# Cross-attention, dense block and eight experts on one core: a second normalisation moved, the routing probabilities spread on chip, three experts in halves

## The chip, the cores and the metric

One NeuronCore of a Trainium2 chip runs the whole program. The metric is device time in microseconds. Three executions of the kernel before took 2065.24, 2065.87 and 2073.77 us (median 2065.87).

## The reference

`x` is 2 batches of 2048 tokens with 512 features; the context has 2 batches of 154 tokens. A cross-attention layer with 16 heads and no softmax, a dense block (512 to 2048 to 512, exact gelu) and a layer of 8 experts follow each other, both with gated residuals.

```python
x = x + tanh(g_xattn) * xattn(_layernorm(x), ctx, ctx, ...)   # attention, then dense block
x = x + tanh(g_ffn) * ffn(_layernorm(x), Wg, W1, b1, W2, b2)  # the experts

# ffn:
logits = einsum('bsh,eh->bse', x, Wg)
Sm = swapaxes(softmax(logits, -1), 1, 2)
G, I = top_k(Sm, 256)                    # each expert takes the 256 best tokens of each batch
ex = take_along_axis(x[:, None], I[..., None], axis=2)
h1 = gelu(einsum('bekh,ehf->bekf', ex, W1) + b1)
out = einsum('bekf,efh->bekh', h1, W2) + b2
new_x = zeros_like(x).at[arange(b)[:, None, None], I].add(G[..., None] * out)
```

## The kernel before, in words

Every large matrix product is done in three fp16 passes: each operand is split into a high part and a remainder, and high*high, high*low and low*high are summed in PSUM. ScalarE makes the high part, VectorE the remainder.

The program is a prologue (context, keys and values folded into one matrix per head, weights split) and 18 stages. Stages 0 to 7 are dense: stage g runs the dense block for chunk g (4 tiles of 128 tokens). Stages 8 to 17 are the expert items of `ITEMS`: expert 0 on batch 0, expert 1 on batch 0, expert 0 on batch 1, expert 1 on batch 1 (256 tokens each, "half" items), then experts 2 to 7 on both batches at once (512 tokens, "full" items).

A stage has 32 slots. TensorE does a block of the up product (`hidden`, 12 matmuls into `ph`) in each even slot and a block of the down product (`down`, into `py`) in each odd one. `gelu` runs on ScalarE, `split_hidden` on VectorE makes the remainder in `sb_hreg`, and `down` waits for it. Everything else is an event that `phase_events(g)` puts into a slot; each engine walks the same table in order and does its part of every event. An event late on one engine holds all that stands behind it on that engine. The events that matter here:

- In dense stage g, for tile j of chunk g+1: `a` splits the normalised input and SP turns it into `sb_xT` by a DMA transpose; `B` and `C` are the two halves of the query product (24 matmuls together); VectorE then normalises the heads in a chain of small instructions and writes `sb_qreg`; `N` and `Q` prepare the next tile; `d` splits the query (VectorE line 1209) and SP transposes it into `sb_qreg` (line 739); `F` is the attention product on it (24 matmuls), followed by a chain on VectorE; `g` does the same for the normalised dense input.
- For chunk g-1, the second normalisation and the routing: `Y` takes the statistics of tile j (lines 1224, 1226), `y` makes the four deviations in a chain of 11 small instructions (lines 1230 and 1083 to 1090), `Z` writes the normalised tile (line 1238), which SP stores in DRAM; `H` transposes it on TensorE (line 1614), VectorE copies it (line 1401), `L` multiplies it by the gate weights (line 1701) and VectorE copies the logits.
- For batch b: `s1`, `ex`, `s2` are the softmax over experts; `pt` transposes the probabilities (line 1705), SP stores them in DRAM and reads them back 16 times (`spread`), so that each partition holds one expert's 2048 probabilities; `kc` and `k` are 8 steps of a search for the 256th largest value (a compare with count over 128x2048 on VectorE, line 1270, then one matmul over `sb_enough`, line 1708); `th`, `tt`, `cp` mark the tokens and their positions; `O` and `M` make an expert's list by one-hot rows and 32 small matmuls.
- For an item: `gather` fetches token rows from DRAM (GpSimd), `T` splits and transposes one tile of them (ScalarE line 1006, VectorE line 1220, SP line 758), `v` converts a weight group of 1 MB that SP loads (ScalarE 1040 and 1044, VectorE 1444 and 1447, into a ring of four groups in `sb_wq_wp`); `scatter` adds the scaled result into DRAM at the end of the stage.

`pa`, two banks of PSUM, is shared by all events on TensorE in turn: an event starts when VectorE has emptied the bank used two events earlier.

## Time and profile before

| | us |
|---|---|
| executions | 2065.24, 2065.87, 2073.77 |
| the profiled execution | 2062.52 |
| its span | 2060.8 |
| TensorE busy | 1852.2 (90%) |
| VectorE busy | 1210.5 (59%) |
| ScalarE busy | 657.2 (32%) |
| GpSimd busy | 406.9 (20%) |
| mean granted TensorE clock | 0.958 of full speed |

TensorE is the busiest engine from the first dense stage to the end, so the questions are where it waits, and where its clock is halved. A stage begins here at the start of its first `split_hidden` (line 1439): stage 1 at 338.4 us, stage 5 at 910.6, stage 6 at 1068.8, stage 7 at 1214.8, stage 8 at 1305.4 and stage 12 at 1533.3. A matmul's end in the trace is modelled: one of 512 columns is shown 0.379 us long while the next starts 0.216 us after it.

### The profile page before, as it was taken

How to read it: one execution, taken by the hardware profiler on the slowest of the kernel's cores; microseconds unless marked ns; L12 is line 12 of the kernel's file. 1: busy time of each engine (PE TensorE's matmuls, PEld its weight loads, DVE VectorE, ACT ScalarE, POOL GpSimd, SP SyncE). 2: the span in 40 equal slices, each digit the busy share in tenths (PEclk: the TensorE clock that was granted, in tenths of full speed). 3: DMA queues.
4: the chain of work that ended last, by engine and by line, in shares of the span. 5: the costliest groups of instructions: out<-in, count | busy, mean ns of one | idle time of the engine just before them, and what ended most of it. 6: DMA issues, size and time to landing. Idle time of an engine off the chain costs nothing.

```text
span 2060.8 us, 25002 instructions
## 1 busy us (share of the span) xinstructions
PE 1852.2 (90%) x9366; PEld 899.2 (44%) x9366; DVE 1210.5 (59%) x2763; ACT 657.2 (32%) x987; POOL 406.9 (20%) x311
## 2 busy tenths in 40 slices
PE   4966898999999998988998999968989999999995
PEld 2432343444444444434444445635644444444442
DVE  7756767566756666656666666555464554645441
ACT  3212333222222222222222234423344444444441
POOL 3222222221312212212212200011210303203012
PEclk9988999999999999999999999989999999999998
DMA  6102432222232222241222144433274545545441
GB/s 211 54 11 87 102 82 57 57 56 52 49 76 66 57 62 42 51 73 42 46 57 47 35 141 167 131 50 98 58 189 130 134 121 153 137 146 139 122 122 21
DMA packets 248805, 181.79 MB, mean 88 GB/s; under 512 B 157602, under 2 KB 205106, under 8 KB 248430
## 3 DMA queue, kind: packets, MB, share of 16 engines
q1 hardware_dynamic: 241518, 163.42, 30.1%
q0 software_dynamic: 7168, 16.78, 4.5%
q8 instruction: 75, 1.23, 0.2%
q14 instruction: 44, 0.36, 0.1%
HBM read 115.02 MB, written 27.39 MB: 69 GB/s over the span
## 4 chain that ended last, share of the span: by engine, by line
PE 63%; DVE 26%; DMA 3%; ACT 3%; issue 3%; POOL 1%; SPq 1%; POOLq 0%; ACTq 0%; DVEq 0%
PE ph L1621 25%; PE py L1656 22%; PE pa L1621 11%; DVE sb_hreg L1439 3%; DVE sb_qreg L1126 2%; DVE sb_nwt L1088 2%; DVE sb_nwt L1086 2%; PE pa L1701 1%; DVE sb_nwt L1117 1%; DVE sb_qb_xh L1162 1%; DVE sb_nwt L1090 1%; DMA sb_arena<-sb_xT 1%; DVE sb_nwt L1193 1%; DVE sb_wp L1209 1%; DVE sb_arena L1180 1%
## 5 line engine op out<-in xcount | busy, mean ns | idle before, releaser
L1439 DVE SCALAR_TENSOR_TENSOR sb_hreg<-sb_hreg 128x512 f16<-128x512 f32 (+1 forms) x288 | 210.8, 732 | 489.2 <-ACT sb_hreg L1029 488.3
L1621 PE MATMUL ph<-sb_arena,sb_w 128*128 128x512 f16 (+1 forms) x1920 | 424.6, 375 | 15.7 <-DVE sb_w L1101 7.3
L1656 PE MATMUL py<-sb_w,sb_hreg 128*128 128x512 f16 x1728 | 402.5, 382 | 8.8 <-DVE sb_hreg L1439 8.7
L1656 PE MATMUL py<-sb_wq_wp,sb_hreg 128*128 128x512 f16 x1344 | 312.0, 381 | 12.4 <-DVE sb_hreg L1439 12.3
L1621 PE MATMUL ph<-sb_arena,sb_wq_wp 128*128 128x512 f16 (+1 forms) x1536 | 312.0, 354 | 0.0
L1621 PEld LDWEIGHTS ph<-sb_arena,sb_w 128*128 128x128 f16 x1920 | 195.0, 103 | 220.6 <-issue 41.2
L1656 PEld LDWEIGHTS py<-sb_w,sb_hreg 128*128 128x128 f16 x1728 | 168.8, 99 | 205.4 <-DVE sb_hreg L1439 14.0
L1024 ACT ACTIVATE sb_hreg<-ph,sb_b1m 128x512 f32<-128x512 f32 (+1 forms) x160 | 96.2, 601 | 407.4 <-PE ph L1621 406.3
L1020 ACT ACTIVATE sb_hreg<-ph,sb_b1d 128x512 f32<-128x512 f32 x128 | 87.8, 686 | 429.9 <-PE ph L1621 429.9
L1621 PEld LDWEIGHTS ph<-sb_arena,sb_wq_wp 128*128 128x128 f16 x1536 | 151.0, 99 | 147.1 <-issue 1.1
L1656 PEld LDWEIGHTS py<-sb_wq_wp,sb_hreg 128*128 128x128 f16 x1344 | 129.9, 98 | 166.4 <-DVE sb_hreg L1439 16.9
L1621 PE MATMUL pa<-sb_wq_wp,sb_xT 128*128 128x512 f16 x768 | 174.7, 385 | 11.4 <-DMA sb_xT<-sb_wp 8.1
L1029 ACT ACTIVATE sb_hreg<-sb_hreg 128x512 f16<-128x512 f32 (+1 forms) x288 | 167.7, 582 | 9.2
L893 POOL TENSOR_TENSOR sb_arena<-sb_arena,sb_gs 128x512 f32<-128x512 f32 x32 | 45.4, 1420 | 581.1 <-DVE sb_arena L1469 581.1
L1621 PE MATMUL pa<-sb_wq_wp,sb_qreg 128*128 128x512 f16 x672 | 149.6, 379 | 2.7 <-DMA sb_qreg<-sb_wp 2.7
L856 POOL TENSOR_TENSOR sb_arena<-sb_arena,sb_rows 128x512 f32<-128x512 f32 x32 | 40.5, 1266 | 504.2 <-DVE sb_arena L1180 504.2
L969 ACT ACTIVATE sb_sq<-pa 128x512 f32<-128x512 f32 x64 | 38.2, 597 | 286.3 <-PE pa L1621 217.1
L1621 PEld LDWEIGHTS pa<-sb_wq_wp,sb_xT 128*128 128x128 f16 x768 | 75.8, 99 | 107.4 <-issue 20.5
L844 POOL TENSOR_TENSOR sb_qb_xh<-sb_qb_xh,sb_rows 128x512 f32<-128x512 f32 x32 | 51.9, 1623 | 284.3 <-DVE sb_qb_xh L1167 284.3
L1621 PEld LDWEIGHTS pa<-sb_wq_wp,sb_qreg 128*128 128x128 f16 x672 | 65.6, 98 | 82.4 <-issue 3.9
L1176 DVE SCALAR_TENSOR_TENSOR sb_qb_xh<-pa,sb_qb_xh 128x512 f32<-128x512 f32 x28 | 19.4, 691 | 116.1 <-PE pa L1621 116.1
L1444 DVE SCALAR_TENSOR_TENSOR sb_wq_wp<-sb_wp,sb_wq_wp 128x1024 f16<-128x1024 f32 x60 | 79.9, 1332 | 9.4 <-ACT sb_wq_wp L1040 9.4
(223 smaller groups left out, 1841.8 us busy)
## 6 DMA issues: line engine op xcount, KB each, us to landing
sb_wp<-in_L_ffn_W_dram SPq DMA_DIRECT2D x136, 512.0 KB, 4.4
sb_xin<-in_x_dram SPq DMA_DIRECT2D x32, 256.0 KB, 2.6
out_dram<-sb_arena SPq DMA_DIRECT2D x32, 256.0 KB, 2.7
z_scratch<-sb_z SPq DMA_DIRECT2D x30, 256.0 KB, 2.0
sb_z<-in_L_xattn_w_dram SPq DMA_DIRECT2D x22, 256.0 KB, 3.1
sb_zT<-in_L_xattn_w_dram SPq DMA_DIRECT2D x10, 256.0 KB, 3.3
sb_rows<-in_L_ffn_b_dram SPq DMA_DIRECT2D x10, 256.0 KB, 4.8
sb_arena<-in_L_xattn_wk_dram SPq DMA_DIRECT2D x4, 512.0 KB, 7.5
```

What stands on the lines that cost most here:

```text
L844: ch(pool.tensor_tensor(xh, xh, g1r, ALU.mult))
L893: ch(pool.tensor_tensor(y, y, gs[:, e, at:at + 1].broadcast_to([P, D]), ALU.mult))
L1020: act.activation(gf[:, s % 2, :], ph[:, s % 2, :], ACT.Gelu, bias=b1d[:, s:s + 1], scale=QK_BACK).then_inc(gelu_done, 1)
L1024: act.activation(gf[:, s % 2, 0:N], ph[:, s % 2, 0:N], ACT.Gelu_apprx_tanh, bias=bias, scale=QK_BACK).then_inc(gelu_done, 1)
L1029: act.activation(hT[:, s % 2, 0, 0:N], gf[:, s % 2, 0:N], ACT.Copy, scale=HS).then_inc(h_high, 1)
L1086: ch(TT(w, y, y, ALU.mult))
L1088: ch(STT(w, w, -0.5, a, ALU.mult, ALU.mult))
L1126: TT(dst[h].rearrange("p (h d) -> p h d", d=HD), src[h].rearrange("p (h d) -> p h d", d=HD), nwt[:, 1, 8 * h:8 * h + 8].unsqueeze(2).broad ...
L1439: STT(hT[:, i, 1, 0:N], gf[:, i, 0:N], HS, hT[:, i, 0, 0:N], ALU.mult, ALU.subtract).then_inc(h_split, 1)
L1444: STT(lo, raw_up(n), WS, hi, ALU.mult, ALU.subtract).then_inc(mw_lo, 1)
L1621: x = mm(out, lhs(a, k), rhs(b, k), start=(k == 0 and i == 0), stop=(k == n - 1 and i == 2))
L1656: x = mm(py[:, q, :], hT[:, s % 2, a, j * P:(j + 1) * P], w_of(b), start=(s == 0 and i == 0), stop=(s == FT - 1 and i == 2))
```

## The change

Four things are changed in the table of events, and one in the engines' code.

1. In dense stages (g from 1 to 7) the statistics `Y` stand in slots 0 to 3 instead of all in slot 1, `y` in slot 4 instead of 3, and the `Z`, `H`, `L` of the four tiles move back: `Z` to 6, 12, 17, 23 (from 3, 8, 14, 19), `H` to 10, 16, 21, 26 (from 5, 10, 16, 21), `L` two slots behind its `H` instead of one.
2. The probabilities are spread without DRAM: GpSimd writes them into `rep`, 16 copies side by side (`px`, 4 copies of 128x512), TensorE transposes that in 4 events of 4 transposes each (`pt`), and VectorE copies each bank back into `rep`. SP's store and 16 loads are gone.
3. The search of batch 0 begins in stage 5 instead of late in stage 4, with its compares outside the slots of `F`; that of batch 1 takes a step every 6 slots instead of every 3 and lasts into the third expert stage.
4. Expert 2 is done in two half items. There are 19 stages: expert 0, 1, 2 on batch 0, expert 2, 0, 1 on batch 1, then experts 3 to 7 in full. 76 weight groups are converted instead of 68; the lists of expert 2, batch 0, are made in stage 7.

```diff
-ITEMS = [(0, (0,)), (1, (0,)), (0, (1,)), (1, (1,))] + [(e, (0, 1)) for e in range(2, 8)]
+HALVES = 6
+HALF_DENSE = 4
+ITEMS = [(0, (0,)), (1, (0,)), (2, (0,)), (2, (1,)), (0, (1,)), (1, (1,))] + [(e, (0, 1)) for e in range(3, 8)]
-ROUTE = (5, 10, 16, 21)
+ROUTE = (10, 16, 21, 26)
...
     for m in range(4, 8):
-        use[DENSE + 1, m] = load(1, m, DENSE + 1, (5, 9, 13, 20)[m - 4])
-        use[DENSE + 3, m] = use[DENSE + 1, m]
+        load(1, m, DENSE + 1, (5, 9, 13, 17)[m - 4], 1)
+    for m in range(8):
+        load(2, m, DENSE + (1 if m < 3 else 2), (21, 25, 29, 1, 5, 9, 13, 17)[m], 2, *((3,) if m >= 4 else ()))
     for m in range(4):
-        use[DENSE + 3, m] = load(1, m, DENSE + 3, 4 * (m + 2))
+        load(2, m, DENSE + 3, (5, 9, 13, 17)[m], 3)
+    for m in range(8):
+        load(1, m, DENSE + (3 if m < 3 else 4 if m == 3 else 5), (21, 25, 29, 1, 5, 9, 13, 17)[m], 5)
...
     if 1 <= g < DENSE:
-        put(1, *[("Y", g - 1, j) for j in range(4)])
-        put(3, ("y", g - 1))
         for j in range(4):
-            put(ROUTE[j] - 2, ("Z", g - 1, j))
+            put(j, ("Y", g - 1, j))
+        put(4, ("y", g - 1))
+        for j in range(4):
+            put((6, 12, 17, 23)[j], ("Z", g - 1, j))
             put(ROUTE[j], ("H", g - 1, j))
-            put(ROUTE[j] + 1, ("L", g - 1, j))
+            put(ROUTE[j] + 2, ("L", g - 1, j))
+    if g == HALF_DENSE + 1:
+        put(1, ("s1", 0), ("ex", 0), ("s2", 0), ("px", 0))
+        for n in range(4):
+            put((4, 9, 15, 20)[n], ("pt", 0, n))
...
-        put(12, ("L", 7, 3), ("s1", 1), ("ex", 1), ("s2", 1))
-        put(14, ("pt", 1))
+        put(12, ("L", 7, 3))
+        put(14, ("s1", 1), ("ex", 1), ("s2", 1), ("px", 1))
+        for n in range(4):
+            put(19 + n, ("pt", 1, n))
     for k in range(STEPS):
-        for s, name in ((20 + 3 * k, "kc"), (22 + 3 * k, "k")):
+        for s, name in ((22 + 6 * k, "kc"), (26 + 6 * k, "k")):
...
+    if i == 1:
+        put(0, ("gather", 2))
+        put(12, ("T", 2, 0))
+        put(14, ("T", 2, 1))
...
+            def widen(b):
+                pool.wait_ge(tk_prob, b + 1)
...
+                for n in range(4):
+                    pool.tensor_copy(rep[b][:, 512 * n:512 * n + 512].rearrange("p (t c e) -> p t c e", t=4, c=P // E),
+                                     prob_of(b)[:, 4 * n:4 * n + 4, :].unsqueeze(2).broadcast_to([P, 4, P // E, E])
+                                     ).then_inc(tk_wide, 1)
...
-                    pe.wait_ge(tk_prob, i[0] + 1)
-                    tr(out[:, 0:P], prob_of(i[0]).rearrange("p t e -> p (t e)"), ident[:, :]).then_inc(pe_aux, 1)
+                    pe.wait_ge(tk_wide, 4 * i[0] + i[1] + 1)
+                    for n in range(4):
+                        at = (4 * i[1] + n) * P
+                        x = tr(out[:, n * P:(n + 1) * P], rep[i[0]][:, at:at + P], ident[:, :])
+                    x.then_inc(pe_aux, 1)
```

TensorE at the start of dense stage 1, before: the query product on `sb_xT`, then blocks on `py` and `ph`, the first `H` and `L`, and `F` on `sb_qreg`.

```order
L1621 MATMUL pa<-sb_wq_wp,sb_xT 128x512 x24
L1656 MATMUL py<-sb_w,sb_hreg 128x512 x12
L1621 MATMUL ph<-sb_arena,sb_w 128x512 x12
L1656 MATMUL py<-sb_w,sb_hreg 128x512 x12
L1614 MATMUL pa<-sb_ident,sb_z 128x128 x4
L1621 MATMUL ph<-sb_arena,sb_w 128x512 x12
L1701 MATMUL pa<-sb_wgT,sb_zT 128x8 x4
L1656 MATMUL py<-sb_w,sb_hreg 128x512 x12
L1621 MATMUL pa<-sb_wq_wp,sb_qreg 128x512 x24
L1621 MATMUL pa<-sb_wq_wp,sb_xT 128x512 x24
```

The same place after the change (the lines are 16 higher):

```order
L1637 MATMUL pa<-sb_wq_wp,sb_xT 128x512 x24
L1672 MATMUL py<-sb_w,sb_hreg 128x512 x12
L1637 MATMUL ph<-sb_arena,sb_w 128x512 x12
L1672 MATMUL py<-sb_w,sb_hreg 128x512 x12
L1637 MATMUL ph<-sb_arena,sb_w 128x512 x12
L1672 MATMUL py<-sb_w,sb_hreg 128x512 x12
L1637 MATMUL pa<-sb_wq_wp,sb_qreg 128x512 x24
L1637 MATMUL pa<-sb_wq_wp,sb_xT 128x512 x24
L1637 MATMUL ph<-sb_arena,sb_w 128x512 x12
L1672 MATMUL py<-sb_w,sb_hreg 128x512 x12
L1637 MATMUL ph<-sb_arena,sb_w 128x512 x12
L1630 MATMUL pa<-sb_ident,sb_z 128x128 x4
```

The first `H` and `L` no longer stand ahead of `F`; five blocks are left between the query product and `F`, and `H` follows two blocks behind.

VectorE at the same place, before, from the preparation of the next tile (lines 1167, 1162) through the chain of deviations to the split of the query (line 1209):

```order
L1167 TENSOR_SCALAR sb_qb_xh<-sb_xin,sb_mv,sb_stat 128x512
L1162 TENSOR_SCALAR sb_qb_xh<-sb_xin,sb_mv,sb_stat 128x512
L1230 TENSOR_SCALAR sb_nwt<-sb_mv 128x4
...
L1090 SCALAR_TENSOR_TENSOR sb_stat<-sb_nwt 128x4
L1238 TENSOR_SCALAR sb_z<-sb_arena,sb_mv,sb_stat 128x512
L1439 SCALAR_TENSOR_TENSOR sb_hreg<-sb_hreg 128x512
L1209 TENSOR_TENSOR sb_wp<-sb_qreg,sb_wp 128x1024
L1401 COPY sb_zT<-pa 128x512
L1203 TENSOR_TENSOR sb_wp<-sb_qb_xh,sb_wp 128x512
```

The same after the change:

```order
L1187 TENSOR_SCALAR sb_qb_xh<-sb_xin,sb_mv,sb_stat 128x512
L1182 TENSOR_SCALAR sb_qb_xh<-sb_xin,sb_mv,sb_stat 128x512
L1244 BN_STATS sb_st<-sb_arena 128x6
L1246 BN_AGGR sb_mv<-sb_st 128x2
L1455 SCALAR_TENSOR_TENSOR sb_hreg<-sb_hreg 128x512
L1250 TENSOR_SCALAR sb_nwt<-sb_mv 128x4
...
L1110 SCALAR_TENSOR_TENSOR sb_stat<-sb_nwt 128x4
L1229 TENSOR_TENSOR sb_wp<-sb_qreg,sb_wp 128x1024
L1223 TENSOR_TENSOR sb_wp<-sb_qb_xh,sb_wp 128x512
L1455 SCALAR_TENSOR_TENSOR sb_hreg<-sb_hreg 128x512
L1258 TENSOR_SCALAR sb_z<-sb_arena,sb_mv,sb_stat 128x512
```

`Z` has moved behind the query's split, but the chain of deviations still stands ahead of it, now with one pair of statistics and a split of the hidden part as well.

VectorE in stage 9 (expert 1, batch 0), before: two compares of the search (line 1270) and a conversion of a weight group (lines 1444, 1447).

```order
L1270 TENSOR_SCALAR sb_qb_xh,sb_count<-sb_rows,sb_bits 128x2048
L1273 TENSOR_SCALAR sb_enough<-sb_count 128x1
L1439 SCALAR_TENSOR_TENSOR sb_hreg<-sb_hreg 128x256
L1290 TENSOR_SCALAR sb_bits<-pa 128x1
L1293 TENSOR_TENSOR sb_bits<-sb_bits 128x1
L1296 TENSOR_TENSOR sb_bits<-sb_bits,sb_steps 128x1
L1270 TENSOR_SCALAR sb_qb_xh,sb_count<-sb_rows,sb_bits 128x2048
L1273 TENSOR_SCALAR sb_enough<-sb_count 128x1
L1444 SCALAR_TENSOR_TENSOR sb_wq_wp<-sb_wp,sb_wq_wp 128x1024
L1447 SCALAR_TENSOR_TENSOR sb_wq_wp<-sb_wp,sb_wq_wp 128x1024
L1439 SCALAR_TENSOR_TENSOR sb_hreg<-sb_hreg 128x256
```

In stage 9 after the change: a compare (line 1290), conversions (lines 1460, 1463), a tile of gathered tokens (line 1240).

```order
L1455 SCALAR_TENSOR_TENSOR sb_hreg<-sb_hreg 128x256
L1290 TENSOR_SCALAR sb_qb_xh,sb_count<-sb_rows,sb_bits 128x2048
L1293 TENSOR_SCALAR sb_enough<-sb_count 128x1
L1460 SCALAR_TENSOR_TENSOR sb_wq_wp<-sb_wp,sb_wq_wp 128x1024
L1463 SCALAR_TENSOR_TENSOR sb_wq_wp<-sb_wp,sb_wq_wp 128x1024
L1455 SCALAR_TENSOR_TENSOR sb_hreg<-sb_hreg 128x256 x2
L1306 TENSOR_SCALAR sb_bits<-pa 128x1
L1309 TENSOR_TENSOR sb_bits<-sb_bits 128x1
L1312 TENSOR_TENSOR sb_bits<-sb_bits,sb_steps 128x1
L1240 SCALAR_TENSOR_TENSOR sb_xT<-sb_xin,sb_xT 128x512
L1460 SCALAR_TENSOR_TENSOR sb_wq_wp<-sb_wp,sb_wq_wp 128x1024
L1463 SCALAR_TENSOR_TENSOR sb_wq_wp<-sb_wp,sb_wq_wp 128x1024
```

One compare now stands where two stood, and between two compares come two weight groups and a token tile where one group or none did.

## Rows read from the trace of the kernel before

**Rows 1.** The page, chain that ended last, shares by engine and by line
```profile
PE 63%; DVE 26%; DMA 3%; ACT 3%; issue 3%; POOL 1%; SPq 1%; POOLq 0%; ACTq 0%; DVEq 0%
```

**Rows 2.** Waits of TensorE: who, for whom, us, times, longest
```profile
PE pa L1614 <- DVE sb_z L1238: 36.8, 16, 4.0
...
PE pa L1708 <- DVE sb_enough L1273: 18.8, 5, 13.7
PE pa L1701 <- DVE sb_zT L1401: 17.4, 11, 2.0
...
PE pa L1621 <- DMA sb_xT<-sb_wp: 8.1, 2, 7.2
```

**Rows 3.** Windows: dense stages 1 to 4, 5, 6; length, busy by engine, PEclk, DMA, GB/s
```profile
338.40:910.60 572.20, 536.02 (x2497) 250.71 (x2497) 360.27 (x889) 140.82 (x212) 133.45 (x97) 0.97 0.26 56
910.60:1068.80 158.20, 138.65 (x628) 63.53 (x628) 98.62 (x246) 34.27 (x53) 33.39 (x25) 0.94 0.28 55
1068.80:1214.80 146.00, 134.18 (x624) 62.69 (x625) 91.22 (x210) 33.44 (x52) 30.91 (x23) 0.96 0.26 57
```

**Rows 4.** Timeline in dense stage 3; start, us, engine, line, [idle before]
```profile
639.12 2.75 PE L1656 MATMUL py<-sb_w,sb_hreg 128*128 128x512 f16 x12
...
639.62 1.51 POOL L844 TENSOR_TENSOR sb_qb_xh<-sb_qb_xh,sb_rows 128x512 f32<-128x512 f32 x1 [9.22 <-DVE sb_qb_xh L1167]
639.91 1.24 DVE L1230 TENSOR_SCALAR sb_nwt<-sb_mv 128x4 f32<-128x4 f32 x1
...
645.13 0.55 DVE L1238 TENSOR_SCALAR sb_z<-sb_arena,sb_mv,sb_stat 128x512 f32<-128x512 f32 x1
...
645.82 1.09 PE L1614 MATMUL pa<-sb_ident,sb_z 128*128 128x128 f32 x4 [3.95 <-DVE sb_z L1238]
646.20 1.22 DVE L1209 TENSOR_TENSOR sb_wp<-sb_qreg,sb_wp 128x1024 f16<-128x1024 f32 x1
...
646.70 4.93 PE L1621 MATMUL ph<-sb_arena,sb_w 128*128 128x512 f16 x12
...
647.44 1.63 SPq L739 DMA_TRANSPOSE sb_qreg<-sb_wp  x1
...
654.87 5.34 PE L1621 MATMUL pa<-sb_wq_wp,sb_qreg 128*128 128x512 f16 x24
...
677.85 1.34 PE L1701 MATMUL pa<-sb_wgT,sb_zT 128*128 128x8 f32 x8 [1.66 <-DVE sb_zT L1401]
```

**Rows 5.** Timeline in dense stage 0, the same place
```profile
225.18 5.34 PE L1621 MATMUL pa<-sb_wq_wp,sb_qreg 128*128 128x512 f16 x24 [2.73 <-DMA sb_qreg<-sb_wp]
```

**Rows 6.** Line 739, transposes of the query parts on SP's queue
```profile
DMA to landing us min/median/max: 4.2/4.3/5.9
```

**Rows 7.** Windows: the first five expert stages, 8 to 12
```profile
1305.40:1373.50 68.10, 51.08 (x340) 33.99 (x341) 33.00 (x83) 18.17 (x36) 0.82 (x1) 0.87 0.36 82
1373.50:1431.70 58.20, 47.87 (x355) 31.27 (x353) 36.98 (x88) 22.64 (x43) 11.07 (x10) 0.92 0.41 108
1431.70:1477.20 45.50, 45.32 (x391) 31.22 (x390) 20.66 (x83) 15.29 (x34) 3.66 (x4) 0.99 0.18 36
1477.20:1533.30 56.10, 47.95 (x351) 30.04 (x350) 31.70 (x77) 27.89 (x48) 10.92 (x10) 0.94 0.60 156
1533.30:1619.10 85.80, 84.57 (x450) 39.03 (x448) 43.70 (x82) 38.28 (x52) 9.80 (x10) 1.00 0.50 138
```

**Rows 8.** Timeline in stages 8 and 11
```profile
1352.45 2.35 DVE L1270 TENSOR_SCALAR_CACHE_REDUCE sb_qb_xh<-sb_rows,sb_steps 128x2048 uint8<-128x2048 f32 x1 [12.16 <-DMA sb_rows<-prob_scratch]
...
1504.54 0.63 ACT L1006 ACTIVATE sb_xT<-sb_xin 128x512 f16<-128x512 f32 x1 [4.61 <-DMA sb_arena<-sb_xT]
...
1510.12 2.31 PE L1656 MATMUL py<-sb_wq_wp,sb_hreg 128*128 128x512 f16 x5 [5.68 <-DVE sb_hreg L1439]
```

**Rows 9.** Lines, VectorE: remainders of an expert weight group
```profile
L1444 DVE SCALAR_TENSOR_TENSOR sb_wq_wp<-sb_wp,sb_wq_wp 128x1024 f16<-128x1024 f32 x60 | 79.9, 1332 | 9.4 <-ACT sb_wq_wp L1040 9.4
...
L1447 DVE SCALAR_TENSOR_TENSOR sb_wq_wp<-sb_wp,sb_wq_wp 128x1024 f16<-128x1024 f32 x60 | 73.1, 1218 | 0.0
```

More of the change, by code:

```diff
@@ L119, in conversions, with load @@
     at[DENSE, 3] = [11]
-    use = {(DENSE, m): order.index((0, m, None)) for m in range(GROUPS)}
-    use.update({(DENSE + 2, m): order.index((0, m, None)) for m in range(GROUPS)})
+    use = {(DENSE + i, m): order.index((0, m, None)) for i in (0, 4) for m in range(GROUPS)}
     use.update({(DENSE + 1, m): order.index((1, m, m)) for m in range(4)})
     ring = 4
-    def load(e, m, g, slot):
+    def load(e, m, g, slot, *used):
         nonlocal ring
@@ L155, in put, with lists @@
         at[p] += events
+    def lists(e, b, p):
+        for n in range(4):
+            put(p + n, ("O", e, b, n))
+        put(p + 6, ("M", e, b))
     if g == DENSE - 1:
@@ L172, in phase_events @@
                 put(b + off, (name, g + 1, j))
-                if g in (5, 6) and name == "F":
-                    put(b + off, ("kc", 0, 4 * (g - 5) + j))
-                    put((12, 17, 23, 28)[j], ("k", 0, 4 * (g - 5) + j))
             if j == 0 and g:
@@ L185, in phase_events @@
         put(29, ("s", g + 2), ("N", g + 2, 0))
-        pass
-    if g == 4:
-        put(26, ("s1", 0), ("ex", 0), ("s2", 0))
-        put(28, ("pt", 0))
     if g == DENSE - 1:
-        for n in range(4):
-            put(9 + n, ("O", 0, 0, n))
-            put(14 + n, ("O", 1, 0, n))
-        put(14, ("M", 0, 0), ("gather", 0))
-        put(19, ("M", 1, 0), ("gather", 1))
+        lists(0, 0, 9)
+        lists(1, 0, 14)
+        lists(2, 0, 20)
+        put(15, ("gather", 0))
+        put(20, ("gather", 1))
         for n, p in enumerate((23, 24, 27, 28)):
@@ L239, in phase_events @@
                 put(13 + 3 * q, ("T", i + 1, q))
-        if i >= 3 and i + 2 < len(ITEMS):
-            e = ITEMS[i + 2][0]
+        if i + 2 < len(ITEMS):
             for b in range(2):
-                for n in range(4):
-                    put(16 + 8 * b + n, ("O", e, b, n))
-                put(24 + 4 * b, ("M", e, b))
+                lists(ITEMS[i + 2][0], b, 15 + 9 * b)
     for p in range(SLOTS):
@@ L541, in build @@
         tk_prob = sem("topk_prob")
-        s_pst = [sem(f"topk_stored{b}") for b in range(B)]
-        s_rep = [sem(f"topk_spread{b}") for b in range(B)]
+        tk_wide = sem("topk_widened")
         tk_cnt = sem("topk_counts")
@@ L908, in event @@
                     gather(*i)
+                elif name == "px":
+                    widen(*i)
             pool.wait_ge(s_crow, 2)
```

96 lines of the change are left out of this document (48 added, 48 removed).

## The prediction

> **What bounds the kernel.** I read the chain that ended last first: TensorE holds 63% of it and VectorE 26% [rows 1]. TensorE is the bound, and a good quarter of the chain is TensorE standing behind VectorE. The list of TensorE's waits says where: 16 waits of 36.8 us for the normalised tile `sb_z` and 11 of 17.4 us for its transposed copy `sb_zT`, both in the second normalisation of the dense stages; 5 of 18.8 us for the search (`sb_enough`), one of them 13.7 us; 2 of 8.1 us for `sb_xT`, one of 7.2 us [rows 2]. Then the windows by stage: dense stages 1 to 4 take 572.2 us (143 each), stage 5 takes 158.2 and stage 6 takes 146.0, at a granted clock of 0.97, 0.94 and 0.96 of full speed [rows 3]. The clock has two levels, 2.4 and 1.2 GHz, so a mean of 0.97 is 6% of the time at the lower one. Last, the timeline of one dense stage, for what stands behind each wait [rows 4].
>
> **Dense stages, what goes.** Stages 1 to 6 hold nearly all of the 36.8 + 17.4 = 54.2 us of waits for `sb_z` and `sb_zT`; I count 54. `H` gets four or more slots behind its `Z`, and `L` two blocks behind its `H`. A block of 12 matmuls takes 5.34 - 2.75 = 2.59 us (24 against 12, [rows 4]), so `L` has 5.2 us after `H`; it had 2.6 and waited 1.66 more [rows 4], which is 4.3 with the transposes' tail. Covered, by about 0.9 us.
> The halved clock: 1 - clock, doubled, by length is 34 us of stages 1 to 4, 19 of stage 5 and 12 of stage 6 at 1.2 GHz [rows 3]; half of the 65 us, 32, is lost where TensorE works. Part lies inside the waits and costs nothing more; I take 26. The first block after the wait for `sb_z` took 4.93 us, not 2.75 [rows 4]: the clock was at the lower level there, after TensorE had stood 3.95 us.
> Stage 5's wait of 7.2 us for `sb_xT` [rows 2] is a transpose on SP's queue behind the 17 transfers of the spread; they are gone. 7.
>
> **Dense stages, what comes.** The step that I distrust is `F` of tile 0. `H` and `L` stood ahead of it and now do not. TensorE issued the block at 639.12, was ready for `H` at 645.82 - 3.95 = 641.9 and had two blocks and `L` left before `F`. Now the two blocks run at once, and TensorE is at `F` at 641.7 + 2 x 2.59 = 646.9. `F` needs the transposed query. VectorE finished its split at 646.20 + 1.22 = 647.4, SP issued the transpose at 647.44 [rows 4], and it lands 4.3 us after issue (median of 28, [rows 6]). In the changed order the chain of deviations still stands ahead of that split; only `Z` (0.55 us) has gone, and one tile's statistics have come. Its first small instruction took 1.24 us while GpSimd was in its 1.51 us multiply [rows 4], so part of the chain is held up by GpSimd, and work put before it costs less than its own length. I take 647.0 for the split's end, 651.3 for landing: a wait of 4.4 us. Bounds: 2.5 if the chain runs clear of GpSimd, 5.5 if all that was added adds up. Stage 0, with no `H` and `L` at all, shows this very wait, 2.73 us, with no chain ahead [rows 5]. So 6 x 4.3 = 26 us come back, and after each the clock may fall as after the 3.95 us wait: 4.93 - 2.75 = 2.2 us each, 13 in all (0 to 26).
> The other tiles have no chain between `C` and `d`, and their `F` keeps its distance: 0, at worst 1 us each for tile 2, whose `F` is also five slots behind.
> `px`, 4 GpSimd copies of 128x512, is in no row. From below the 0.55 us of VectorE's `Z` (2.2 us for four), from above 1.51 us of a GpSimd multiply of that shape (6.0); the latter is the nearer row, so 6.0. It runs in slot 1 of stage 5 ahead of `Q`, and VectorE's small instructions meet it. Cost 0 to 6, taken as 2, since VectorE waits for `C` in that stretch anyway.
> The Trainium skill, SBUF: State Buffer, section on the shared port pair, says that GpSimd and VectorE take this pair as an exclusive lock for a whole instruction and the other fully blocks. The trace agrees (1.24 us against 1.51). By it alone all 6 us would be lost, and the sum would be 4 us worse.
> `pt`: four transposes took 0.88 us from 645.82 to 646.70 at the low clock [rows 4], so 0.45 at full; 16 are 1.8 us per batch. The compares moved away from `F` cost nothing: VectorE is busy 98.6 of 158.2 us and waits for `F` in between.
> Dense sum: -54 - 26 - 7 + 26 + 13 + 2 + 2 = -44 us.
>
> **Stages 7 and 8.** Stage 7 gets one list more (32 small matmuls, about 1 us, which stages 10 and after lose). +1.
> Stage 8 takes 68.1 us at clock 0.87 [rows 7]. VectorE sat 12.16 us until the read-back of the probabilities landed [rows 8], TensorE 13.7 us behind it [rows 2]. That goes; `px` starts in slot 14 and each of its copies (1.5 us) is hardly slower than a slot (1.3 us), so `pt` in slots 19 to 22 waits 0 to 2 us. Of the other waits for `sb_enough` (18.8 - 13.7 = 5.1 us) some 2 us are here, and 0.13 x 68.1 x 2 = 18 us at half clock less the 11 or so within the wait leave 3 us. 68.1 - 13.7 - 2 - 3 + 2 = 51.
>
> **Halves.** The other stages before take 58.2, 45.5, 56.1, and 85.8 the full one that is cut up: 313.7 with stage 8 [rows 7]. A half is not dearer than half a full item in matmuls: stage 10, with three lists in it and no conversions, takes 45.5; half of 85.8 is 42.9. What makes a half long is VectorE and the transposes. A weight group costs VectorE 1.33 + 1.22 = 2.55 us [rows 9] and a compare 2.35 [rows 8].
> Stage 9: VectorE was busy 37.0 us [rows 7] with four groups and four compares; with seven groups and five compares it is 37 + 7.7 + 2.4, less the marks and one list (about 4): 43, as much as TensorE's own 43. A few pair-ups of compare and group overrun: 48.5.
> Stage 10: three lists, search's end and five groups: 20.7 + 12.8 + 2.4 + 5 = 41 us of VectorE against 47 of TensorE: 50.5.
> Stage 11: seven groups, and two token tiles two slots apart (2.6 us). In stage 11 before, ScalarE waited 4.61 us for the previous tile's transpose, and TensorE 5.68 us in turn [rows 8]; there, three slots apart and behind a weight load. I take 3 us: 46.
> Stage 12: two lists, nothing loaded but one group: 45. Stage 13: six groups, two lists, four tiles: 48.
> Sum of six: 51 + 48.5 + 50.5 + 46 + 45 + 48 = 289, against 313.7: -25. The eight extra groups (8 x 2.55 = 20 us of VectorE) are in it, hidden by TensorE except as counted. The five full items keep their time.
>
> **The sum.** -44 + 1 - 25 = -68 on the profiled execution's 2062.5: 1994.5. The median of the runs is 3.4 us above that execution, so 1998.
>
> **Rivals.**
> *The waits go and nothing takes their place.* The split of the query is early enough. Then 26 + 13 + 2 us more are won: 1957. For it: before, `F` of tile 0 starts in stage 3 without a wait of its own [rows 4]. Against it: that start is 8 us later than TensorE would now come, and rows 5. 0.16.
> *The halves run as long as the old ones.* Mean of the four before: 57.0. Six at 57 are 342, 53 more than my sum: 2051. For it: the same transposes behind weight loads, closer together. Against: the read-back's 13.7 us alone are 3.4 of that mean. 0.13.
> *Slower.* Token tiles stand two slots apart, each transpose queued behind a 1 MB group on SP; ScalarE waits for it ahead of its gelu, VectorE for ScalarE, TensorE for VectorE. It decides where a half lasts 289 + 68 = 357 / 6 = 59.5 us. At 5.7 us with the clock's fall (8 in all) for each of two tiles a half costs 42.9 + 16 and 7 for VectorE, 66: 396, or 2105. For it: rows 8. Against: in stage 10 two tiles two slots apart cost nothing (45.5). 0.05.
> *It does not do what it says.* A GpSimd copy through the broadcast view is many times 1.5 us and the search starts late as before: stage 8 stays at 65 and stage 5 at 150, about 2020. 0.04.
>
> **Chances and range.** The forecast, with 1970 to 2028 for its own bounds (the wait at `F` from 2.5 to 5.5 with and without the clock's fall is -24 to +20, the halves 8 us either way), has 0.62. What a measurement of this kernel can tell from no change is about 0.5%, 10 us. Faster by more: 0.62 + 0.16 + 0.04 and 0.11 of the 0.13, 0.93. Slower: 0.05. Same: 0.02. The range that leaves 2 in 10 out goes from just below the first rival to 2040: 1950 to 2040.
>
> **What would show it.** Right: no wait of TensorE for `sb_z` or `sb_zT` in stages 1 to 6; in each, one wait of 2.5 to 5.5 us ahead of `F` of tile 0, put down to the transpose into `sb_qreg`, and dense stages of 136 to 139 us; stage 5 near 142; no 13.7 us before the first search matmul; six halves of 45 to 51 us. Wrong: dense stages of 131 us (nothing came at `F`), or halves above 55 us with ScalarE waiting for the transpose of `sb_xT`.

## The result and the profile after

The changed kernel took 1993.92 us (median of 4 runs, 1990.86 to 1994.75); in the same comparison the kernel before took 2066.18 us (2065.24 to 2073.77). The ratio is 0.964, with a 95% interval of 0.9615 to 0.9665: 72 us faster. The forecast was 1998 us.

| | before | after |
|---|---|---|
| median of the runs, us | 2066.18 | 1993.92 |
| span of the profiled execution | 2060.8 | 1992.7 |
| TensorE busy | 1852.2 | 1829.1 |
| VectorE busy | 1210.5 | 1241.7 |
| GpSimd busy | 406.9 | 417.3 |
| mean granted clock | 0.958 | 0.974 |

First the chain that ended last, of the kernel after, to hold against [rows 1]:

```profile
PE 67%; DVE 20%; DMA 5%; ACT 3%; issue 2%; POOL 1%; SPq 0%; POOLq 0%; ACTq 0%; DVEq 0%
```

TensorE's share has risen and VectorE's has fallen, but DMA holds 5% instead of 3%: something that is transposed by DMA has come onto the path. TensorE's list of waits, after (engine, tile, line, for whom: us in total, times, longest), names it:

```profile
PE pa L1637 <- DMA sb_qreg<-sb_wp: 30.3, 10, 4.9
...
PE pa L1637 <- DMA sb_xT<-sb_wp: 6.5, 6, 1.3
PE pa L1637 <- issue: 5.3, 2, 4.5
```

Of [rows 2], `sb_z` (36.8 us) and `sb_zT` (17.4 us) are gone, and so is `sb_enough` (18.8 us). In their place stands the transposed query: 30.3 us (2.7 of them in stage 0, which had this wait before too, [rows 5]), and one such wait of 4.5 us more that the list books as "issue". The windows of the dense stages 1 to 4, 5 and 6 and of stage 7, after (stretch, length, busy by engine with counts, granted clock, DMA share, GB/s), answer to [rows 3]:

```profile
338.60:892.90 554.30, 527.32 (x2494) 248.37 (x2495) 356.02 (x882) 137.46 (x208) 135.44 (x97) 0.98 0.25 58
892.90:1035.60 142.70, 134.68 (x645) 63.84 (x643) 99.49 (x244) 38.29 (x57) 36.67 (x29) 0.99 0.23 52
1035.60:1174.50 138.90, 130.72 (x626) 61.67 (x627) 99.66 (x223) 33.16 (x51) 29.19 (x22) 0.99 0.24 57
1174.50:1265.20 90.70, 90.32 (x567) 47.16 (x564) 65.63 (x157) 45.61 (x60) 4.63 (x4) 1.00 0.55 169
```

So stages 1 to 4 gave 17.9 us, stage 5 gave 15.5 and stage 6 gave 7.1. The six half items and the first full one, after, in the same columns, answer to [rows 7]:

```profile
1265.20:1316.20 51.00, 49.36 (x352) 34.63 (x353) 29.23 (x71) 18.55 (x37) 2.86 (x5) 1.00 0.26 87
1316.20:1364.00 47.80, 43.24 (x297) 28.22 (x295) 41.93 (x68) 28.27 (x49) 8.47 (x7) 1.00 0.62 167
1364.00:1414.60 50.60, 46.22 (x417) 31.64 (x418) 39.01 (x115) 24.67 (x44) 8.12 (x7) 1.00 0.57 166
1414.60:1458.10 43.50, 42.52 (x291) 27.90 (x289) 25.59 (x34) 27.96 (x48) 10.10 (x9) 1.00 0.67 194
1458.10:1504.40 46.30, 43.69 (x353) 29.52 (x352) 21.86 (x66) 17.17 (x36) 12.90 (x9) 1.00 0.39 103
1504.40:1552.00 47.60, 45.82 (x351) 28.95 (x350) 33.26 (x76) 27.52 (x48) 5.33 (x5) 1.00 0.62 153
1552.00:1636.60 84.60, 84.60 (x450) 39.30 (x449) 42.14 (x82) 38.29 (x53) 11.13 (x10) 1.00 0.51 145
```

The six halves sum to 286.8 us where four halves and a full item took 313.7, and no stage among them is below full clock any more; before, stages 8, 9 and 11 stood at 0.87, 0.92 and 0.94 [rows 7]. The whole account of the span: -40.5 in the dense stages 1 to 6, -26.9 in the halves, +0.2 in stage 7 (90.73 against 90.53 us, from the starts of its first `split_hidden`), -1.0 in the first of the five full items that are left (84.6 against 85.6 us): -68.2, where the spans differ by 68.1 us.

What stands behind the new wait is read in the timeline of dense stage 3, after, at the place of [rows 4] (start, us, engine, line, operation, idle time before it and who ended it):

```profile
635.12 1.59 POOL L852 TENSOR_TENSOR sb_qb_xh<-sb_qb_xh,sb_rows 128x512 f32<-128x512 f32 x1
635.51 1.23 DVE L1250 TENSOR_SCALAR sb_nwt<-sb_mv 128x4 f32<-128x4 f32 x1
...
636.77 1.19 DVE L1103 TENSOR_SCALAR sb_nwt<-sb_nwt 128x4 int32<-128x4 int32 x1
...
639.77 1.22 DVE L1229 TENSOR_TENSOR sb_wp<-sb_qreg,sb_wp 128x1024 f16<-128x1024 f32 x1
...
641.02 1.71 SPq L757 DMA_TRANSPOSE sb_qreg<-sb_wp  x1
...
645.45 8.17 PE L1637 MATMUL pa<-sb_wq_wp,sb_qreg 128*128 128x512 f16 x24 [4.48 <-issue]
```

TensorE was at `F` at 645.45 - 4.48 = 640.97, the split of the query ended at 639.77 + 1.22 = 640.99, the transpose was issued at 641.02 and `F` started 4.43 us later. The chain of deviations `y` stands right ahead of the split and lasts from 635.51 to 639.77, 4.3 us, because two of its instructions take 1.2 us each beside one of GpSimd's, where their like take 0.16. And the 24 matmuls of `F` take 8.17 us where 24 took 5.34 [rows 4]: TensorE's clock is at 1.2 GHz after the wait. Two windows of that place, after, show it (the granted clock is the third number from the end):

```profile
641.00:645.00 4.00, 0.00 (x0) 0.00 (x0) 1.66 (x3) 0.00 (x0) 0.00 (x0) 0.92 0.78 147
645.00:649.00 4.00, 3.56 (x9) 1.31 (x10) 0.00 (x0) 0.00 (x0) 0.00 (x0) 0.50 0.44 115
```

### The profile page after: what moved, and what is told of

Read it like the earlier page. It is cut to its first block, busy times and chain, and to the rows that moved or that the text cites. A ratio compares the mean times of both kernels' runs of the same rounds, so it can differ in the third digit from the quotient of the medians.

```text
span 1992.7 us, 25593 instructions
## 1 busy us (share of the span) xinstructions
PE 1829.1 (92%) x9588; PEld 912.1 (46%) x9588; DVE 1241.7 (62%) x2801; ACT 679.0 (34%) x1035; POOL 417.3 (21%) x319
## 3 DMA queue, kind: packets, MB, share of 16 engines
q8 instruction: 77, 1.26, 0.3%
## 4 chain that ended last, share of the span: by engine, by line
PE 67%; DVE 20%; DMA 5%; ACT 3%; issue 2%; POOL 1%; SPq 0%; POOLq 0%; ACTq 0%; DVEq 0%
PE ph L1637 25%; PE py L1672 24%; PE pa L1637 13%; DMA sb_qreg<-sb_wp 2%; DVE sb_hreg L1455 2%; DMA sb_arena<-sb_xT 2%; DVE sb_qreg L1146 1%; DVE sb_nwt L1137 1%; PE pa L1717 1%; DMA sb_xT<-sb_wp 1%; DVE sb_wp L1229 1%; DVE sb_nwt L1108 1%; DVE sb_nwt L1106 1%; DVE sb_nwt L1110 1%; PE py L1637 1%
## 5 line engine op out<-in xcount | busy, mean ns | idle before, releaser
L1637 PE MATMUL ph<-sb_arena,sb_w 128*128 128x512 f16 (+1 forms) x1920 | 402.8, 361 | 8.8 <-DVE sb_w L1121 7.4
L1672 PE MATMUL py<-sb_w,sb_hreg 128*128 128x512 f16 x1728 | 398.0, 379 | 8.4 <-DVE sb_hreg L1455 7.9
L1672 PE MATMUL py<-sb_wq_wp,sb_hreg 128*128 128x512 f16 x1344 | 313.5, 379 | 14.8 <-DVE sb_hreg L1455 14.7
L1637 PEld LDWEIGHTS ph<-sb_arena,sb_w 128*128 128x128 f16 x1920 | 188.0, 99 | 200.3 <-issue 17.9
L1637 PEld LDWEIGHTS ph<-sb_arena,sb_wq_wp 128*128 128x128 f16 x1728 | 168.5, 98 | 133.2
L1044 ACT ACTIVATE sb_hreg<-ph,sb_b1m 128x256 f32<-128x256 f32 (+1 forms) x176 | 100.0, 568 | 354.4 <-PE ph L1637 354.4
L1637 PE MATMUL pa<-sb_wq_wp,sb_qreg 128*128 128x512 f16 x672 | 160.9, 399 | 35.7 <-DMA sb_qreg<-sb_wp 30.3
L862 POOL TENSOR_TENSOR sb_arena<-sb_arena,sb_rows 128x512 f32<-128x512 f32 x32 | 40.5, 1265 | 472.1 <-DVE sb_arena L1200 472.1
L1460 DVE SCALAR_TENSOR_TENSOR sb_wq_wp<-sb_wp,sb_wq_wp 128x1024 f16<-128x1024 f32 x68 | 88.8, 1306 | 14.6 <-ACT sb_wq_wp L1060 14.4
```

Source lines behind the costliest of these rows:

```text
L862: pool.tensor_tensor(a, a, tb2r, ALU.add).then_inc(acc_ready, 1)
L1044: act.activation(gf[:, s % 2, 0:N], ph[:, s % 2, 0:N], ACT.Gelu_apprx_tanh, bias=bias, scale=QK_BACK).then_inc(gelu_done, 1)
L1460: STT(lo, raw_up(n), WS, hi, ALU.mult, ALU.subtract).then_inc(mw_lo, 1)
L1637: x = mm(out, lhs(a, k), rhs(b, k), start=(k == 0 and i == 0), stop=(k == n - 1 and i == 2))
L1672: x = mm(py[:, q, :], hT[:, s % 2, a, j * P:(j + 1) * P], w_of(b), start=(s == 0 and i == 0), stop=(s == FT - 1 and i == 2))
```

## The experiments

The first four ran together beside the kernel before (2066.61 us), the last four too (2064.06 us). All but the fifth and the last start from the changed kernel; those two build on the first.

**1. The chain `y` behind the split of the query.** The forecast puts the wait at `F` down to VectorE's order. If that is so, moving `y` alone must shorten it.

```diff
-        put(4, ("y", g - 1))
+        put(6, ("y", g - 1))
```

> The changed kernel with one number changed: the chain of deviations `y` of the dense stages goes from slot 4 to slot 6, directly ahead of `Z`, so that VectorE splits the query of tile 0 (slot 4) before it. My theory: the 4.5 us wait of `F` in each of stages 1 to 6 is the chain standing ahead of the query's split. Then the split ends about 3 us earlier, the wait falls to 0.5 to 2 us, the clock drop behind it (3.4 or 6.8 us at 1.2 GHz) goes, and the kernel gains 6 x 4 to 5.5 us: 1961 to 1972 us. Rival: GpSimd's three instructions hold VectorE there whatever stands in that place, so the split only moves from one held-up place to another: wait still 3.5 us or more, 1985 to 1994 us. Second rival: the transposes queue on SP: no change, 1994.

Measured: 1966.37 us (1961.56 to 1967.69), ratio to before 0.9506 (0.9469 to 0.9543). The timeline of stage 3 of this kernel:

```profile
623.76 1.51 POOL L850 TENSOR_TENSOR sb_qb_xh<-sb_qb_xh,sb_rows 128x512 f32<-128x512 f32 x1 [11.47 <-DVE sb_qb_xh L1187]
...
625.80 2.22 DVE L1229 TENSOR_TENSOR sb_wp<-sb_qreg,sb_wp 128x1024 f16<-128x1024 f32 x1
626.90 2.24 POOL L856 TENSOR_TENSOR sb_qb_xh<-sb_qb_xh,sb_rows 128x512 f32<-128x512 f32 x1
...
632.53 5.34 PE L1637 MATMUL pa<-sb_wq_wp,sb_qreg 128*128 128x512 f16 x24 [1.33 <-issue]
```

From its waits of TensorE:

```profile
PE pa L1637 <- DMA sb_qreg<-sb_wp: 14.6, 10, 2.8
```

Its window of stages 1 to 4:

```profile
339.30:872.60 533.30, 519.13 (x2494) 246.43 (x2495) 356.43 (x882) 137.46 (x208) 139.40 (x97) 1.00 0.26 60
```

The wait fell from 4.5 to 1.3 us, and `F` is at full clock (24 matmuls in 5.34 us). Stages 1 to 4 are 554.3 - 533.3 = 21.0 us shorter: 4 x 3.2 = 12.8 us of waiting, and the other 8.2 us, 2.05 a stage, are the clock: the 24 matmuls of `F` took 6.95, 7.75, 8.17 and 6.70 us in stages 1 to 4 of the changed kernel and take 5.34 here, which is 8.2 us too. Stage 5 is 5.6 us shorter (137.1 us). Stage 6, which was expected to gain as much, is only 0.6 us shorter (138.3): there two small instructions of the search now stand ahead of the split and take 1.04 and 1.19 us under GpSimd, `F` still waits 2.62 us, and its matmuls take 7.03 us. The split now itself runs under GpSimd and takes 2.22 us instead of 1.22, so the order costs a microsecond that it could still give.

**2. Part 1 undone.** `Y`, `y`, `Z`, `H` and `L` back at their old places, all else as changed.

```diff
-ROUTE = (10, 16, 21, 26)
+ROUTE = (5, 10, 16, 21)
...
+        put(1, *[("Y", g - 1, j) for j in range(4)])
+        put(3, ("y", g - 1))
         for j in range(4):
-            put(j, ("Y", g - 1, j))
-        put(4, ("y", g - 1))
-        for j in range(4):
-            put((6, 12, 17, 23)[j], ("Z", g - 1, j))
+            put(ROUTE[j] - 2, ("Z", g - 1, j))
             put(ROUTE[j], ("H", g - 1, j))
-            put(ROUTE[j] + 2, ("L", g - 1, j))
+            put(ROUTE[j] + 1, ("L", g - 1, j))
```

> The changed kernel with the second normalisation of the dense stages back in its old slots (Y in 1, y in 3, Z in 3, 8, 14, 19, H in 5, 10, 16, 21, L in 6, 11, 17, 22); spread, search and halves as changed. My theory: this part of the change is worth what stages 1 to 4 and 6 gained and a part of stage 5: 17.9 + 7.1 + about 5 = 30 us, so 2020 to 2028 us, with waits for sb_z of 3.9 us back and none for the query at F of tile 0. Rival: the gain of the dense stages comes from the freed SP queue and the search's new slots rather than from these: then under 15 us, below 2009.

Measured: 2017.66 us (2015.48 to 2020.59), ratio 0.9765 (0.9728 to 0.9803). Part 1 is worth 24 us, less than the 26 to 34 that were expected. From this kernel's waits of TensorE, and then its windows of stages 1 to 4, 5 and 6:

```profile
PE pa L1629 <- DVE sb_z L1257: 26.9, 11, 4.0
PE pa L1716 <- DVE sb_zT L1416: 20.1, 13, 2.1
```

The windows, in the columns of those above:

```profile
337.30:908.70 571.40, 535.76 (x2496) 251.13 (x2496) 358.72 (x882) 137.54 (x209) 133.47 (x97) 0.97 0.25 56
908.70:1053.70 145.00, 134.53 (x642) 63.38 (x642) 100.22 (x243) 38.60 (x58) 35.35 (x29) 0.99 0.25 51
1053.70:1195.00 141.30, 131.54 (x626) 61.66 (x627) 100.38 (x223) 32.74 (x50) 29.27 (x22) 0.99 0.24 54
```

Stages 1 to 4 are those of before again (571.4 against 572.2 us), so their whole gain is part 1. Stages 5 and 6 are only 2.3 and 2.4 us longer than in the changed kernel: of their 15.5 and 7.1 us, 13.2 and 4.7 are there without part 1 and belong to the spread and the new slots of the search.

**3. The probabilities through DRAM.** SP's store and 16 loads again instead of part 2, all else as changed. The places are not those of the kernel before: the one transpose stands in slot 4 of stage 5 and in slot 16 of stage 8, where it stood in slot 28 of stage 4 and in slot 14 of stage 8.

```diff
-        put(1, ("s1", 0), ("ex", 0), ("s2", 0), ("px", 0))
-        for n in range(4):
-            put((4, 9, 15, 20)[n], ("pt", 0, n))
+        put(1, ("s1", 0), ("ex", 0), ("s2", 0))
+        put(4, ("pt", 0, 0))
...
-        put(14, ("s1", 1), ("ex", 1), ("s2", 1), ("px", 1))
-        for n in range(4):
-            put(19 + n, ("pt", 1, n))
+        put(14, ("s1", 1), ("ex", 1), ("s2", 1))
+        put(16, ("pt", 1, 0))
...
+                sp.dma_start(prob_rows[b], rep[b][:, 0:P]).then_inc(s_pst[b], 16)
...
+                for c in range(P // E):
+                    sp.dma_start(rep[b][c * E:(c + 1) * E, :].rearrange("p (t n) -> p t n", t=TB),
+                                 by_expert).then_inc(s_rep[b], 16)
```

> The changed kernel with the probabilities spread through DRAM again: one transpose (slot 4 of stage 5, slot 16 of stage 8), SP stores 64 KB and reads them back 16 times, GpSimd's copies and the fifteen other transposes are gone; search slots as changed. My theory: SP's queue is held for about 9 us at 16 issues, so in stage 5 the query's transpose behind it comes about 9 us later and F waits that much longer (stage 5 at 150 to 156), and in stage 8 the first compare still waits some 10 us for the read-back with TensorE behind it (stage 8 at 58 to 63): 2008 to 2020 us together. Rival: with the search spread out the read-back is covered, and only its 3.4 us of transposes and copies are saved: 1990 to 1998.

Measured: 2022.71 us (2021.2 to 2024.46), ratio 0.9785 (0.9749 to 0.9822): 29 us, more than the 14 to 26 that were expected. The timeline in stage 5 of this kernel, and then its windows of stages 5 and 8:

```profile
919.07 9.25 SPq L785 DMA_DIRECT2D sb_wp<-prob_scratch  x16
928.42 9.28 SPq L757 DMA_TRANSPOSE sb_qreg<-sb_wp  x1
...
940.98 2.29 PE L1639 MATMUL pa<-sb_wq_wp,sb_qreg 128*128 128x512 f16 x5 [22.46 <-DMA sb_qreg<-sb_wp]
```

The windows, in the columns of those above:

```profile
892.80:1051.10 158.30, 132.46 (x630) 62.40 (x628) 97.98 (x240) 38.29 (x57) 33.98 (x25) 0.92 0.32 54
1281.10:1345.50 64.40, 50.75 (x337) 33.99 (x338) 26.45 (x68) 18.88 (x37) 0.39 (x1) 0.89 0.38 85
```

Stage 5 is 15.6 us longer and stage 8 13.4: together all of the 29. The 16 loads hold SP's queue for 9.25 us, as was reckoned; but the query's transpose behind them then takes 9.28 us on the queue, not the 1.7 of stage 3, `F` starts 12.56 us after its issue, and TensorE stands 22.46 us. That the transpose itself is held so long was in neither sum; what holds it was not tried. The 15.6 us of stage 5 are the price of the read-back at this place, right ahead of the query's transpose. In the kernel before, the 16 loads stood late in stage 4 and TensorE waited 7.2 us behind them [rows 2]. What the spread gave against that kernel is therefore read elsewhere, and only together with other parts: 13.2 us in stage 5 with the new slots of the search (experiment 2), and 68.1 - 54.2 = 13.9 us in stage 8 with the old items (experiment 4).

**4. Part 4 undone.** Expert 2 as one full item, with the search step, the slots of the tail and the conversions of before.

```diff
-HALVES = 6
+HALVES = 4
-ITEMS = [(0, (0,)), (1, (0,)), (2, (0,)), (2, (1,)), (0, (1,)), (1, (1,))] + [(e, (0, 1)) for e in range(3, 8)]
+ITEMS = [(0, (0,)), (1, (0,)), (0, (1,)), (1, (1,))] + [(e, (0, 1)) for e in range(2, 8)]
...
-        for s, name in ((22 + 6 * k, "kc"), (26 + 6 * k, "k")):
+        for s, name in ((20 + 3 * k, "kc"), (22 + 3 * k, "k")):
```

> The changed kernel with expert 2 as one full item again (18 stages, 68 weight groups, the lists, gathers and the second search of the kernel before, a search step every 3 slots), but with the dense stages, the first search and the on-chip spread as changed. My theory: stages 8 to 12 take 51 to 54 + 58 + 45.5 + 56 + 86 = 297 to 299 us against 286.8 for the six halves and what differs in stage 7 and the first full item: 2004 to 2008 us. Rival: the halves gave the whole gain of the expert stages (about 26 us) and the spread none: 2018 to 2022.

Measured: 2005.19 us (2004.17 to 2007.78), ratio 0.9705 (0.9668 to 0.9741): 11 us. Its windows of stages 8, 9 and 11:

```profile
1262.00:1316.20 54.20, 49.62 (x355) 34.71 (x356) 35.67 (x86) 18.89 (x37) 2.94 (x5) 1.00 0.25 81
1316.20:1373.50 57.30, 46.50 (x358) 30.72 (x356) 37.29 (x89) 22.79 (x43) 11.68 (x10) 0.94 0.42 111
...
1418.30:1476.20 57.90, 49.03 (x351) 30.13 (x350) 31.70 (x76) 27.82 (x48) 11.11 (x11) 0.91 0.62 159
```

With the spread on chip but the old items, stage 8 is cured (54.2 us against 68.1) and stages 9 and 11 are not (57.3 and 57.9 us, against 58.2 and 56.1 in [rows 7]). In the changed kernel these stages are 47.8 and 43.5 us. The gain of the halves lies there, and they come with wider spacing of lists, compares and groups; which of these spacings does most was not separated.

The three experiments cost 24 + 29 + 11 = 64 us, but this does not divide the 72: the 29 hold for the new places of the read-back, and the new slots of the first search were not undone alone.

**5. The statistics behind `a`.** On top of the first: after the change TensorE waits 1.24 us per stage for the transpose of `sb_xT`, early in the stage. The statistics `Y` of tile 0 stand in slot 0, ahead of `a`; here those of tiles 0 and 1 both stand in slot 1.

```diff
-            put(j, ("Y", g - 1, j))
+            put((1, 1, 2, 3)[j], ("Y", g - 1, j))
```

> The kernel of the first experiment (chain `y` in slot 6) with the statistics `Y` of tiles 0 and 1 in slot 1 instead of slots 0 and 1, so that VectorE splits the normalised input of tile 0 (event `a`, slot 0) first. Theory: the 1.2 us that TensorE waits for sb_xT at the start of stages 2 to 5, new with the change, is the 0.87 us of statistics ahead of that split; it goes, for 4 x 1.2 + 0.5 = 5 us: 1959 to 1963 us, and the wait at F of tile 0 stays at 1.3. Rival: the transpose is late for another reason (the stores of the stage's results ahead of it on SP): no change, 1966.

Measured: 1960.53 us (1958.57 to 1965.52), ratio 0.95 (0.9451 to 0.9548). Stages 1 to 4 took 530.3 us against 533.3, and the wait for `sb_xT` fell from 6.4 us in all to 2.7. The cause holds: in stages 2 to 5 the wait fell from 1.24 to 0.44 us, which is about the statistics' own 0.87. It was expected to go, and 0.44 us are left. The medians, from two comparisons, are 6 us apart; the windows of stages 1 to 4 bear out 3 of them, and 2.8 us lie in the prologue (stage 1 starts at 336.5 instead of 339.3 us), which the edit does not touch. That the total fell into the range expected is partly luck.

**6. Three times the GpSimd copies.** Each `px` writes its four tiles three times over. This prices the copies that the forecast distrusted.

```diff
+                    ch(pool.tensor_copy(rep[b][:, 512 * n:512 * n + 512].rearrange("p (t c e) -> p t c e", t=4, c=P // E),
+                                     prob_of(b)[:, 4 * n:4 * n + 4, :].unsqueeze(2).broadcast_to([P, 4, P // E, E])
+                                     ))
+                ch.wait()
+                for n in range(4):
...
```

> The changed kernel with each of GpSimd's copies of `px` done three times (12 instead of 4 per batch; the copies took 0.60 to 1.07 us each). It measures what four of them cost. Theory: in stage 5 they run while VectorE waits for the query product, and 4 cost under 0.5 us; 8 more run 5 us longer and reach the head normalisation's small instructions, so stage 5 gets 1 to 3 us longer, and stage 8, where the transposes follow them at once, 3 to 5 us: 1997 to 2002 us. Rival (every GpSimd instruction blocks VectorE for its whole length): 5 us in each stage and the clock's fall: 2004 us or more.

Measured: 1999.58 us (1995.86 to 2001.13), ratio 0.9684 (0.9637 to 0.9732). Of this kernel, the copies on GpSimd in stage 8 (duration in ns min/median/max, first and last start), and who waited for them (us, times); then its windows of stages 5 and 8:

```profile
L886 POOL COPY sb_rows<-sb_prob x4: 613/614/617, 1300.4 to 1302.0; 128x512 f32<-128x512 f32 x4
...
  PE pa L1733: 2.3, 1
```

The windows, in the columns of those above:

```profile
892.50:1036.00 143.50, 134.51 (x645) 63.65 (x643) 100.64 (x243) 38.26 (x57) 41.17 (x37) 0.99 0.22 52
1266.60:1320.10 53.50, 49.60 (x353) 34.59 (x354) 29.60 (x72) 18.82 (x37) 7.67 (x13) 1.00 0.22 77
```

A copy takes 0.61 us. Eight more of them, 4.5 to 4.8 us of GpSimd by the windows (41.17 against 36.67, 7.67 against 2.86), cost stage 5 0.8 us, where VectorE's busy time rises by no more than 1.2 us (100.64 against 99.49), and stage 8 2.5 us, where `pt` waits for them (2.3 us). Both are less than was expected (1 to 3 and 3 to 5 us), though the total came out in its range. In the changed kernel, with four, neither stage waits for a copy.

**7. The next tile later.** On the changed kernel: `y` stays, but the preparation of tile 1 (`N`, `Q`) goes from slot 2 to slot 4, out of the way of the query chain of tile 0. If any VectorE work ahead of the split counts, and not `y` as such, this must help too.

```diff
-                put(START[j + 1] - 3, ("N", g + 1, j + 1))
-                put(START[j + 1] - 3 + (j > 0), ("Q", g + 1, j + 1))
+                put(START[j + 1] - 3 + 2 * (j == 0), ("N", g + 1, j + 1))
+                put(START[j + 1] - 3 + (j > 0) + 2 * (j == 0), ("Q", g + 1, j + 1))
```

> The changed kernel with `N` and `Q` of tile 1 in slot 4 behind the query's split of tile 0 instead of slot 2, so that GpSimd's three instructions do not lie over the chain of deviations, which stays ahead of the split. Theory: the chain took 4.3 us with GpSimd's 4.4 us over it and takes 2.2 us clear of it, the split starts 2.5 to 3.5 us earlier, and F of tile 0 waits 1 to 2 us instead of 4.5, with the clock's fall gone: 1966 to 1975 us, nearly what moving the chain gave. Rival: the chain's own 11 instructions are the cost: the wait stays above 3 us, 1985 or more. What could spoil it: `a` of tile 1 now stands 4 us later on VectorE and holds the split of the hidden part.

Measured: 1970.66 us (1966.82 to 1971.47), ratio 0.9542 (0.9495 to 0.9589). The timeline of stage 3 of this kernel, and then its window of stages 1 to 4:

```profile
625.74 0.16 DVE L1250 TENSOR_SCALAR sb_nwt<-sb_mv 128x4 f32<-128x4 f32 x1
...
627.91 1.22 DVE L1229 TENSOR_TENSOR sb_wp<-sb_qreg,sb_wp 128x1024 f16<-128x1024 f32 x1
...
629.67 1.50 POOL L850 TENSOR_TENSOR sb_qb_xh<-sb_qb_xh,sb_rows 128x512 f32<-128x512 f32 x1 [17.12 <-DVE sb_qb_xh L1187]
...
633.52 5.34 PE L1637 MATMUL pa<-sb_wq_wp,sb_qreg 128*128 128x512 f16 x24 [2.04 <-issue]
```

The windows, in the columns of those above:

```profile
336.40:876.00 539.60, 522.46 (x2494) 247.16 (x2495) 349.13 (x881) 137.04 (x208) 134.09 (x97) 0.99 0.26 59
```

The wait is 2.04 us and stages 1 to 4 are 14.7 us shorter. `y` still stands ahead of the split, but tile 1's multiplies on GpSimd come behind it, and the chain takes 627.91 - 625.74 = 2.2 us instead of 4.3. Half of the time of `y` was GpSimd's. Tile 1's own two instructions on VectorE, 0.54 us each, have gone from ahead of the split as well; the split starts 2.4 us earlier against the query product, and 2.1 of these are the chain. The fall of the clock was expected to go and is still there in two of the four stages: behind the waits of 2.06 and 2.08 us in stages 2 and 4 the 24 matmuls take 7.03 us, behind those of 2.06 and 2.04 us in stages 1 and 3 they take 5.34.

**8. All of it: the query first.** `y` in slot 6, `Y` in slots 1, 1, 2 and 5, `d` of tiles 0 and 2 one slot earlier, tile 1's preparation in slot 4.

```diff
-            put(j, ("Y", g - 1, j))
-        put(4, ("y", g - 1))
+            put((1, 1, 2, 5)[j], ("Y", g - 1, j))
+        put(6, ("y", g - 1))
...
-            for off, name in ((0, "a"), (2, "B"), (2, "C"), (4, "d"), (7 + j % 2, "F"), (11, "g")):
+            for off, name in ((0, "a"), (2, "B"), (2, "C"), (4 - (j % 2 == 0), "d"), (7 + j % 2, "F"), (11, "g")):
...
-                put(START[j + 1] - 3, ("N", g + 1, j + 1))
-                put(START[j + 1] - 3 + (j > 0), ("Q", g + 1, j + 1))
+                put(START[j + 1] - 3 + 2 * (j == 0), ("N", g + 1, j + 1))
+                put(START[j + 1] - 3 + (j > 0) + 2 * (j == 0), ("Q", g + 1, j + 1))
```

> Everything together: chain `y` in slot 6, Y in slots 1, 1, 2, 5, the query's split `d` of tiles 0 and 2 one slot earlier (3 and 14), `N` and `Q` of tile 1 in slot 4. Theory: at F of tiles 0 and 2 no wait is left (0.9 to 1.3 us each in six stages before), none for sb_xT, and no fall of the clock: dense stages of 130 to 131 us, 1948 to 1956 us. Rival: VectorE, now at 72% of these stages, becomes late for the split of the hidden part (slots 4 and 6) and gives it back: 1962 or more.

Measured: 1945.97 us (1945.25 to 1948.03), ratio 0.9426 (0.9381 to 0.9471): it beats both kernels, the changed one by 2.4%, and is 2 us below the range expected. The timeline in stage 3 of this kernel, and then its windows of stages 1 to 4, 5 and 6:

```profile
619.55 1.69 SPq L757 DMA_TRANSPOSE sb_qreg<-sb_wp  x1
...
624.98 5.34 PE L1637 MATMUL pa<-sb_wq_wp,sb_qreg 128*128 128x512 f16 x24
```

The windows, in the columns of those above:

```profile
340.30:860.70 520.40, 518.02 (x2495) 246.42 (x2495) 347.17 (x881) 137.35 (x208) 135.06 (x97) 1.00 0.26 61
860.70:995.90 135.20, 132.72 (x645) 63.41 (x643) 97.90 (x243) 38.14 (x57) 36.21 (x29) 1.00 0.24 55
995.90:1128.70 132.80, 128.96 (x626) 61.25 (x627) 97.61 (x223) 33.20 (x51) 29.71 (x22) 1.00 0.25 60
```

The transpose is issued 5.43 us ahead of `F`, which now has no wait; there is none for `sb_qreg` in the whole list of waits, and stages 1 to 4 take 130.1 us each with TensorE busy for all but 0.6 us. That is the "nothing takes their place" of the first rival, which thus exists, but not in the order that the change writes.

## Why the prediction was right, point by point

- **The old waits go: -54 us.** Right. No wait for `sb_z` or `sb_zT` in the dense stages; with part 1 undone they are back (26.9 and 20.1 us in that run).
- **A new wait at `F` of tile 0, 4.4 us, six times.** Right in place, cause and size: 4.55, 4.50, 4.48, 4.53, 4.70 and 4.92 us in stages 1 to 6. TensorE's arrival and the split's end were put 0.1 us apart and were 0.02 apart. Experiments 1 and 7 show the cause by two independent moves on VectorE, experiment 8 by taking it all away. Its range (2.5 to 5.5) held.
- **The clock after it: +13 us, 2.2 each.** Right: experiment 1 gives 2.05 us a stage in stages 1 to 4. The fall is uneven: 8.17 us for 24 matmuls in stage 3 is 2.8 us lost, 6.70 in stage 4 is 1.4, and stages 1, 4, 5 and 6 had half as long a stretch at the lower level as stages 2 and 3 (a granted clock of 0.91 against 0.83 in the 20 us around the wait).
- **Clock won back: -26 us.** Too small by up to 6, and not measured alone. By the windows some 65 us of stages 1 to 6 were at half clock before and 28 after (1 - clock, doubled, by length): 37 us less, worth 18.5 at most, where the sum had -26 + 13 = -13.
- **The dense sum: -44.** Measured -40.5 (835.9 against 876.4 us). The waits of the next point, which the sum had not, add 11, and the waits at `F` are 27.7 instead of 26; the cheap copies give 2 back and the clock up to 5.5. What is left then, under 2 us, is within the rounding of the clock in the windows.
- **A small miss: the transpose of `sb_xT`.** The sum allowed 0 to 1 us for tile 2 and nothing for tile 0. In fact TensorE waits 1.24 us for `sb_xT` early in each of stages 2 to 5 (0.5 in stage 1), and 0.9 us at `F` of tile 2 in stages 1 to 4 (1.72 in stage 6): 11 us together. The step that failed is the working of "What comes": it followed the added statistics only to the split of the query, while those of tile 0, in slot 0, also stand ahead of the split of tile 0's input. Experiment 5 shows this: with them behind, the wait is 0.44 us. What makes tile 2's wait was not tried by itself; it is still 0.9 us in experiments 1, 5 and 7 and is gone in experiment 8, where `d` of tile 2 stands one slot earlier.
- **`px`: 6.0 us of GpSimd, cost 2.** Too dear. The four copies took 2.98 us in stage 5 and about 2.5 in stage 8, 0.61 us each where nothing else held them, not 1.5: the row taken as the nearer one, a multiply of the same shape, was the wrong neighbour. It reads two operands, and its 1.51 us are not its shortest: the same instruction takes 1.27 elsewhere in the trace. Experiment 6 puts even three times as many at 0.8 us in stage 5. VectorE is lengthened under GpSimd, in the chain (1.23 us instead of 0.16) and in the split of experiment 1 (2.22 instead of 1.22). With these the rule of a shared port pair on which one engine fully blocks the other agrees (the Trainium skill, SBUF — State Buffer, section "Who interferes with whom"). That section limits it to VectorE's instructions in a two-port mode or with two SBUF inputs. The forecast left the limit out when it priced all of GpSimd's time by the rule; at that price the extra copies of experiment 6 would cost stage 5 4.5 us, but VectorE's busy time rose by 1.2 and the stage by 0.8.
- **Stage 5: near 142; stage 7: +1; stage 8: 51.** 142.7, +0.2 and 51.0. What the spread gave stage 5 was not measured by itself (with the search's new slots it was 13.2 us, by experiment 2): experiment 3 prices the read-back at 13 to 16 us a time, but in stage 5 at another place, where TensorE stands 22.46 us instead of the 7.2 us for `sb_xT` that the forecast counted.
- **The halves: 51, 48.5, 50.5, 46, 45, 48, sum 289.** 51.0, 47.8, 50.6, 43.5, 46.3, 47.6, sum 286.8. Only stage 11 is off by more than 1.3 us. The 3 us charged there for two token tiles two slots apart did not come: of the kernel after, the timeline shows ScalarE's wait and TensorE's last one of that place:

```profile
1436.95 0.63 ACT L1026 ACTIVATE sb_xT<-sb_xin 128x512 f16<-128x512 f32 x1 [1.61 <-DMA sb_arena<-sb_xT]
...
1442.13 1.47 PE L1672 MATMUL py<-sb_wq_wp,sb_hreg 128*128 128x512 f16 x6 [0.37 <-DVE sb_hreg L1455]
```

  1.61 us against the 4.61 of [rows 8], and 0.37 against 5.68: ScalarE's wait is shorter than the slack that `gelu` has ahead of TensorE. In experiment 4, with the old items, ScalarE waits 4.67 us there again:

```profile
1445.67 0.63 ACT L1016 ACTIVATE sb_xT<-sb_xin 128x512 f16<-128x512 f32 x1 [4.67 <-DMA sb_arena<-sb_xT]
```

  The rival "slower" rested on this wait doubling; it was shorter here.
- **The full items keep their time.** The first is 84.6 us instead of 85.6; that was not forecast, and its cause was not tried.
- **The total: -68.** Measured between the profiled executions -68.1, closer than its terms deserve: the dense stages gave 3.5 us less than the sum, stage 7 took 0.8 less, the halves gave 2 more and the first full item 1 more. That these cancel is luck. The 3.4 us that the forecast added for the median did not come either: the median after is 0.8 us below the profiled execution.

## What to carry to other kernels

When a wait is moved off a path, ask first who now comes early: here TensorE arrived at the next block just as VectorE finished its input, and a DMA transpose of 4.4 us lay bare, with 2 us of clock behind it. That new wait could be told in advance from two timestamps of the old trace, and its cure was again only an order: on the engine that feeds the transpose, the work on it goes first and all that feeds later slots goes behind, which gave 48 us more on top of the change's 72. A chain of instructions of 0.16 us is worth moving out from under another engine's long one even where its own length is small.

## What the runs showed of the hardware

- A GpSimd copy of 128x512 fp32 from a source read through a repeated view takes 0.61 us (0.60 to 1.07), against 1.51 us in the median, 1.27 at the least, for its multiply of that shape.
- VectorE and GpSimd lengthen each other both ways: in experiment 1 VectorE's split took 2.22 us instead of 1.22, and the GpSimd instruction that met it 2.24 us instead of 1.26.
- A DMA transpose issued on SP behind 16 loads of the read-back held the queue for 9.28 us, and the block that needed it started 12.56 us after its issue; in stage 3 of the changed kernel, with nothing right ahead, it was 1.71 and 4.43 us.
- After TensorE had stood 4.5 us its granted clock was at 1.2 GHz (0.50 in the window behind it); after 1.3 us, in experiment 1, the mean over stages 1 to 4 is 1.00. In between the wait alone does not decide it: it fell after 2.62 us in stage 6 of experiment 1 and after 2.06, 2.08 and 2.22 us in stages 2, 4 and 5 of experiment 7, and not after 2.06, 2.04 and 2.48 us in its stages 1, 3 and 6.
